# The rows of ones under the attention keys: one ScalarE instruction in place of eight GpSimd memsets

### Which function is being tuned?

```python
x = L0_attn_x                                   # (4, 512, 512) f32
x = _layernorm(x + _L0_attn_ref(x, ...))        # state-space layer: decays tanh(|p|)·p/|p|, scan, small MLP, 4 deep
x = _layernorm(x + _L0_ffn_ref(x, ...))         # 4-bit weights
x = _layernorm(x + _L1_attn_ref(x, ...))        # 32 heads of 16, 8 key heads, rope, causal softmax
x = _layernorm(x + _L1_ffn_ref(x, ...))
x = _layernorm(x + _L2_attn_ref(x, ...))        # the same kind of attention
x = _layernorm(x + _L2_ffn_ref(x, ...))         # experts
x = _layernorm(x + _L3_attn_ref(x, ...))        # the same kind of attention
x = _layernorm(x + _L3_ffn_ref(x, ...))
```

### Which lines change?

The eight memsets and their entries in the scheduler's lists go. VectorE, as its first instruction, writes one f32 column `pair` whose 32 bits are two bf16 ones. ScalarE, ahead of everything else, copies that column, broadcast, over partitions 96 to 127 of `kt` seen as 4096 f32 elements per partition. The first DMA of keys waits for a semaphore of its own.

```diff
+TWO_ONES = 1.0 + 16256 / (1 << 23)
...
         if k[0] == 0:
-            return [("POOL", "ones", (k_,), 870) for k_ in range(NKV)] + [("DVE", "tab_a", (), 5000), ("POOL", "tab_pow", (), 960), ("DVE", "tab_b", (), 1071),
+            return [("DVE", "tab_a", (), 5000), ("POOL", "tab_pow", (), 960), ("DVE", "tab_b", (), 1071),
...
-    if name == "ones":
-        return [("tab_pow", ())]
...
     if name == "keys":
-        return [("cw", (n, CH - 1)), ("ones", (NKV - 1,))] + ([("exp_full", (15, UNITS_EXP[1] - 1))] if late(n) else [])
+        return [("cw", (n, CH - 1))] + ([("exp_full", (15, UNITS_EXP[1] - 1))] if late(n) else [])
...
-          ('offset', 0): -5682, ('offset', 2): -1726, ('offset', 4): 13420, ('offset', 6): -536, ('ones', 2): -336,
+          ('offset', 0): -5682, ('offset', 2): -1726, ('offset', 4): 13420, ('offset', 6): -536,
...
+        one_pair = flat_sem("one_pair")
+        key_ones = flat_sem("key_ones")
...
+        pair = sb("pair", [P, 1], F32)
...
                 if n == 0:
-                    sp.wait_ge(made["ones"], counted("ones", NKV - 1))
+                    sp.wait_ge(key_ones, 1)
...
+            act.wait_ge(one_pair, 1)
+            act.activation(flat_kt[KROWS:P, :], pair[KROWS:P].broadcast_to((P - KROWS, NKV * T)), ACT.Copy).then_inc(key_ones, 1)
+
             for kind, k in flow.order["ACT"]:
...
-                elif kind == "ones":
-                    pool.memset(kt[:, :, k[0], :], 1.0).then_inc(made["ones"], 1)
...
+            dve.memset(pair[:], TWO_ONES).then_inc(one_pair, 1)
             re, im, lca, lcb = (phz[:, 4 * k:4 * k + 4] for k in range(4))
```

### What did one profiled run look like?

One profiled execution on the slowest core, in us unless ns is written; L12 is line 12 of the kernel. 1 busy time (PEld: TensorE's weight loads), 2 busy tenths in 40 slices (PEclk: granted clock), 3 DMA queues, 4 the chain that ended last, 5 costly groups with the idle time before them and its releaser, 6 DMA issues.

```text
span 577.6 us, 11281 instructions; the slowest of 8 cores (561.2 to 577.6 us)
## 1 busy us (share of the span) xinstructions
PE 527.2 (91%) x3956; PEld 347.6 (60%) x3956; DVE 397.8 (69%) x1136; ACT 312.8 (54%) x676; POOL 141.4 (24%) x202
## 2 busy tenths in 40 slices
PE   3898797978898999999989999999999899999995
PEld 2897675767555566558675655645666465544442
DVE  6788855569799983365489999866788877342121
ACT  1237742676877576525449776652448987422110
POOL 7123421463232042116015332312402000000000
PEclk9999998999789999999999999999999899999999
DMA  6930076257333003005575140006373330000000
GB/s 153 254 102 30 1 220 162 74 142 212 92 101 117 3 3 131 1 1 163 171 233 166 59 148 19 3 3 186 92 251 93 76 111 2 2 1 0 1 0 36
DMA packets 57689, 52.23 MB, mean 90 GB/s; under 512 B 17698, under 2 KB 47778, under 8 KB 57506
## 3 DMA queue, kind: packets, MB, share of 16 engines
q1 hardware_dynamic: 57634, 51.52, 30.5%
HBM read 40.52 MB, written 10.75 MB: 89 GB/s over the span
## 4 chain that ended last, share of the span: by engine, by line
PE 52%; DVE 6%; issue 4%; ACT 4%; DMA 1%; POOL 1%; SPq 0%; POOLq 0%; ACTq 0%; DVEq 0%
PE ps L1732 9%; PE ps L1624 7%; PE ps L1601 7%; PE ps L1635 6%; PE ps L1657 4%; PE ps L1683 4%; PE ps L1692 2%; PE ps L1717 2%; PE ps L1747 2%; DVE peaks L2381 2%; ACT area L1922 2%; PE ps L1472 2%; PE ps L1574 2%; PE ps L1564 1%; PE ps L1570 1%
## 5 line engine op out<-in xcount | busy, mean ns | idle before, releaser
L2381 DVE TENSOR_REDUCE peaks<-ps 128x4 f32<-128x512 f32 (+2 forms) x208 | 135.7, 680 | 13.1 <-PE ps L1570 6.9
L1922 ACT ACTIVATE area<-ps 128x512 f32<-128x512 f32 x208 | 114.5, 616 | 36.5 <-PE ps L1601 34.8
L1601 PE MATMUL ps<-qt,kt 99*128 99x128 bf16 (+1 forms) x576 | 73.2, 246 | 3.2 <-ACT area L1922 1.2
L2148 POOL TENSOR_SCALAR_AFFINE_SELECT area<-area 128x512 f32<-128x512 f32 x64 | 42.2, 668 | 114.2 <-ACT area L1922 114.2
L1624 PE MATMUL ps<-area,vs 128*32 128x128 f32 (+1 forms) x1152 | 64.4, 333 | 1.2 <-POOL area L2148 0.4
L1601 PEld LDWEIGHTS ps<-qt,kt 99*128 99x128 bf16 x576 | 43.6, 99 | 34.0 <-issue 10.8
L1754 PE MATMUL ps<-ident 128*128 128x128 f32 x362 | 52.5, 288 | 5.1 <-DMA ident<-in_ident 5.1
L1754 PEld LDWEIGHTS ps<-ident 128*128 128x128 f32 x362 | 47.3, 201 | 5.6 <-DMA ident<-in_ident 5.1
L1905 ACT ACTIVATE ps<-cbf 128x512 f32<-128x512 bf16 x64 | 38.6, 611 | 16.8 <-DVE peaks L2381 9.5
L1657 PE MATMUL ps<-xt,wp 128*128 128x256 f32 x176 | 43.2, 386 | 2.1 <-ACT xt L1940 1.2
L1624 PEld LDWEIGHTS ps<-area,vs 128*32 128x32 f32 x1152 | 28.1, 110 | 26.3 <-issue 9.8
(11 more groups left out here) (264 smaller groups left out, 981.0 us busy)
## 6 DMA issues: line engine op xcount, KB each, us to landing
qt<-scr_q SPq DMA_DIRECT2D x16, 384.0 KB, 3.8
big<-in_ffn_gu SPq DMA_DIRECT2D x10, 512.0 KB, 8.6
wp<-in_attn_w SPq DMA_DIRECT2D x3, 1536.0 KB, 7.0
big<-in_ffn_w SPq DMA_DIRECT2D x1, 3072.0 KB, 12.6
wd<-in_attn_w SPq DMA_DIRECT2D x3, 1024.0 KB, 5.5
scr_q<-qp SPq DMA_DIRECT2D x16, 192.0 KB, 2.3
kt<-scr_k SPq DMA_DIRECT2D x6, 384.0 KB, 4.2
scr_q<-qp SPq DMA_DIRECT2D x16, 128.0 KB, 2.2
```

The lines of the kernel that those rows point to most:

```text
L1601: mm = pe.matmul(bank[:, at:at + width(n) - lo], kt[0:SROWS, attn_of(n) % 2, g % 8, key * P:(key + 1) * P], qt[0:SROWS, p % QSLOTS, GQ * ( ...
L1922: act.activation(probs[:, at * 512:(at + 1) * 512], bank_of("exp", g, i), ACT.Exp, scale=1.0 / 16 if attn_of(g // 8) == 1 else 0.25).then_ ...
L2148: pool.affine_select(block_, block_, [[0, GQ], [1, P]], ALU.is_ge, zero, base=0, channel_multiplier=-1).then_inc(made["cut"], 1)
L2381: dve.tensor_reduce(to, blocks, AX.X, ALU.max, negate=True).then_inc(made["negmax"], 1)
```

### How long did it take before?

| | before |
|---|---|
| time, median of 3 | 577.91 us (577.45 to 581.87) |
| the profiled execution, slowest core | 577.6 us, other cores from 561.2 |
| TensorE (PE) busy | 527.2 us, 91% |
| VectorE (DVE) busy | 397.8 us, 69% |
| ScalarE (ACT) busy | 312.8 us, 54% |
| GpSimd (POOL) busy | 141.4 us, 24% |
| chain that ended last: PE | 52% of the span |
| busy from 6.80 to 14.10 us: PE, DVE, ACT, POOL | 3.32, 7.08, 0.60, 7.23 us |

### What was expected?

The prediction took the first 24 us, where the change acts, as bound by a chain through VectorE, ScalarE and TensorE, not GpSimd. With added work costing nothing, 577.9 - 1.65 = 576.3 us, range 573.5 to 579.

### What happened to the run time?

The edit saved 0.82% of the run time.

| | before | after |
|---|---|---|
| time, median of 20 runs each | 577.99 us (577.25 to 581.87) | 573.52 us (570.53 to 634.81) |
| ratio, 95% interval | | 0.9918 (0.9898 to 0.9937) |
| span of the profiled execution, slowest core | 577.6 us (core 1) | 574.9 us (core 2) |
| GpSimd busy | 141.4 us | 133.9 us |
| VectorE busy | 397.8 us | 391.3 us |

The kernel got faster by 0.8%, some 4.7 us (577.99 x 0.0082), where 1.65 us was forecast.

A forecast was written before the change was run, and what follows sets the result against it.

The forecast's parts named there:

- The hold: First tables, 7.32 to 14.06 us: GpSimd's memsets hold off one VectorE instruction; removing them removes a stall of 6.6 us.
- 4.8 us of relief is cut to 1.65 us there: TensorE's first projection: tanh and VectorE work come 4.8 us earlier, but TensorE's own stream to 16.85 leaves 1.65 us.
- The forecast of a few tenths: Behind the first projection, up to 112 us: TensorE's longer VectorE waits, sum 3.5 us, may swallow or return a few tenths.
- The cost of the new work: Kernel start: a VectorE memset of about 0.06 us and one ScalarE copy of 32x4096, together costing nothing.
- the bound of 4.8: ScalarE copy at the start: at most 4.8 us, ending by 6.9, with ScalarE idle until 9.25.
- The strongest way to the other side: All engines' order without memsets: TensorE may gain waits like the 2.6 us one, some 581 us; over 1% slower: 0.05.

### Why was the prediction wrong?

The main cause of the outcome: eight back-to-back GpSimd memsets over all 128 partitions held one small VectorE instruction for 6.74 us in five of eight cores; that delayed TensorE's first projection by some 4 us, and behind this wait TensorE ran at half its clock for much of the next 10 us. In all five held cores the second projection took 3.5 us, in the three others 1.9. Without the memsets the kernel took 573.52 us in place of 577.99, ratio 0.9918. With the memsets left in the old kernel and only the held VectorE instructions rewritten with two inputs, the ratio was 0.9888 (0.9841 to 0.9935); with memsets of 128 partitions back in the changed kernel it was 0.9986 (0.9948 to 1.0024).

- **The hold was read rightly.** That the memsets held VectorE, and that their removal would bring TensorE's first projection forward, was read from one row, an instruction of 6.74 us among neighbours of 0.16 us that ended 0.03 us after the last memset. With the same instruction given two inputs it took 0.16 us beside the running memsets. The Trainium skill, SBUF — State Buffer, section "Who interferes with whom", says that a one-input VectorE instruction in its two-port mode and a GpSimd instruction exclude each other fully, while two-input ones meet only GpSimd instructions that read; the kinds of instruction that were held and those that were not agree with it here.
- **The step that failed: "4.8 us of relief is cut to 1.65 us there".** The forecast took as the whole gain the 1.65 us that TensorE had waited for VectorE before its first projection, because its work ahead of that, fed by the second block of `x`, ended only at 16.85. That bound is from the slowest core alone, where that block could be transposed only from 12.75 us on. In the other four held cores TensorE waited 2.6 to 3.8 us. The projection started at 18.9 us in the mean of the five held cores and at 14.9 us after the change: 4.0 us earlier, and the first attention began 4.9 us earlier (107.0 and 102.1). When a block of `x` lands differs by core and execution: the transposes of that block began between 10.1 and 13.0 us in the cores of before, and between 10.3 and 12.1 us after. The one core was a poor guide.
- **What was missing: TensorE's clock.** The two projections were taken as of fixed length. They took 3.67 and 3.52 us before on core 1 and 2.55 and 1.90 us after on core 2. In one held core the granted clock was 0.51 from 18 to 28.5 us, behind the idle wait. Six filler matmuls ahead of the projection in the old kernel, with the hold left as it was, gave 0.9934 (0.9906 to 0.9961): a gain without any earlier start (19.0 us in the held cores). Of two of its cores with the same start, the one at half clock was 3.2 us behind some 14 us later and reached the first attention 3.9 us later; in a second pair 4.0 us had shrunk to 1.1 us by then. The levels, 1.2 and 2.4 GHz, are those that the Trainium skill, TensorE: Matmul & The Clock Gate, names in "What's actually happening", with half rate after idleness. The trace agrees in the held cores: the 16 matmuls of the second projection took 3.5 us in them and 1.9 us in the three others; two cores of the changed kernel ran at the slow rate without such a wait.
- **Some of it was given back.** After the change TensorE waits for VectorE in other places: on the slowest core the longest wait of the transposes for VectorE up to 112 us is 3.2 us, where it was 2.6, and its three largest groups of waits for VectorE sum to 10.1 us (4.1, 3.2 and 2.8), where they were 8.0 (3.5, 2.8 and 1.7). In the profiled pair of cores 6.3 us of lead at the 20th microsecond had become 5.2 us at the first attention. The forecast of a few tenths was too small.
- **The cost of the new work was right.** The ScalarE copy took 3.61 us, under the bound of 4.8, and was over 3.57 us before ScalarE's next work.
- **The strongest way to the other side did not come.** It was that without the memsets the engines' order would come out worse, for some 581 us. TensorE has 3956 matmuls in both traces, in the same sequence through the opening.

How the 0.8% divides between the earlier start and the clock is not settled. The interval of the run with fillers (0.9906 to 0.9961) and that of the change (0.9898 to 0.9937) overlap, while the traces put the gain at the first attention at 1.4 us with the fillers and 4.9 us with the change. The two terms also depend on each other, as the earlier start is a shorter wait too.

### What carries over to other kernels?

Look in a trace for single instructions far longer than their neighbours of the same shape, and for what ends in the same instant on the engine beside; "busy" time can be a hold. GpSimd work that looks free may sit on VectorE: give it to an idle engine, or let the small VectorE instructions beside it take two inputs. And when a wait on TensorE is removed, price what the clock does behind it, on all cores: the metric belongs to the worst of eight, and one core's trace does not show the spread.

### What did the runs show of the hardware that was not expected?

- The hold has mostly two lengths. With eight memsets of 0.95 us over 128 partitions back to back, it lasted 6.74 us, to the end of the last, in five of eight cores, and 1.38 us (once 2.27), to the end of the second (third), in the others; five of eight in each of three profiled kernels. Over 96 partitions it was 1.38 us in all eight. Why 96 and 128 differ was not tried. The Trainium skill, SBUF — State Buffer, section "Who interferes with whom", has the loser blocked until the winner's instruction ends; here one memset took 0.95 us, and in five cores VectorE did not get in between two of them either, so the measured 6.74 us decides.
- The half rate also comes without a wait: after the change, cores 4 and 5 ran both projections in 3.51 us each with no idle time right ahead of them, though their records of the granted clock say 1.00. Core 4:

```profile
13.43 2.34 PE L1756 MATMUL ps<-ident 128*128 128x128 f32 x10
15.56 3.51 PE L1491 MATMUL ps<-area,xt 128*128 128x64 f32 x16
...
19.40 3.51 PE L1491 MATMUL ps<-area,xt 128*128 128x64 f32 x16
```

- At the start of the program the record of the granted clock is no witness. It says 1.00 from 5 to 14 us in every core of both traces, where most of the fillers took about 420 ns in 14 of the 16, and 275 later. In the slowest core of the old kernel it says 1.00 also from 18 to 28 us, where the two projections took 3.67 and 3.52 us. The durations of equal matmuls are the better witness there.
